# Counting edges by one-hot products: one comparison for all places and one for all pairs of a slot

### What does this kernel compute?

```python
def _conv_per_edge(x_src, edge_attr, edge_sh, Wang, Wlin, W1, b1, W2):
    rad = jax.nn.relu(edge_attr @ W1 + b1) @ W2
    g = edge_sh @ Wang.T
    return x_src * g @ Wlin * rad
...
k = _conv_per_edge(x_src, edge_attr, edge_sh, Wang_k, Wlin_k, W1k, b1k, W2k).reshape(e, H, DK // H)
v = _conv_per_edge(x_src, edge_attr, edge_sh, Wang_v, Wlin_v, W1v, b1v, W2v).reshape(e, H, DV // H)
alpha = jnp.einsum('ehq,qk,ehk->eh', q[dst], Wdot, k)
... (softmax over the edges of a node, weighted sum, residual and layernorm)
for i in range(3):
    agg = jax.ops.segment_sum(x[edge_src], edge_dst, num_segments=n)
    h = x + agg
    ... (two dense layers, batch norm)
```

### What was edited?

The numbers of `lo` and `pair` are kept in bfloat16, each written twice side by side, so that an operand can be read as runs of two neighbours. One tensor_tensor comparison then makes all of `ohl`, and one all of `ohp`: for both pairs of a slot with two, for the one pair otherwise. ScalarE's `places` are gone. `ohl` has 126 columns, of which 125 are used. In slots with one pair the takes stand behind `values`. The branch for a second, residual part of the counts moves from ScalarE's queue to SyncE's; it is not entered with these inputs.

```diff
-        iota_pair = sb("iota_pair", [128, PW], F16)
+        iota_pair = sb("iota_pair", [128, PW], BF16)
...
-            def places(m, k, seen):
-                act.wait_ge(s_counted, m + 1)
-                for t in range(2):
-                    for j in range(JA):
-                        off = act.activation(away[:, t, j, :], iota_p[0:P, :], ACT.Abs, bias=loA[:, bass.ds(2 * m + t, 1), j], scale=-1.0)
...
             def mark(m, k):
                 dve.wait_ge(s_counted, m + 1)
-                for t in range(2):
-                    for j in range(JA):
-                        if k == 0:
-                            dve.tensor_scalar(ohl[:, k, t, j, :], iota_p[0:P, :], loA[:, bass.ds(2 * m + t, 1), j], None, ALU.is_equal)
-                        oh_pair = dve.tensor_scalar(ohp[:, k, t, j, :], iota_pair[0:P, :], pairA[:, bass.ds(2 * m + t, 1), j], None, ALU.is_equal)
-                oh_pair.then_inc(s_marked, 1)
+                dve.tensor_tensor(ohl[:, k, :, :].rearrange("p g (c d) -> p g c d", d=2), twice(iota_pair[:, 0:PL], PL), numbers(lo_twice, m, PL), ALU.is_equal)
+                dve.tensor_tensor(ohp[:, k, :, :].rearrange("p g (c d) -> p g c d", d=2), twice(iota_pair[:, :], PW), numbers(pair_twice, m, PW),
+                                  ALU.is_equal).then_inc(s_marked, 1)
+
+            def marks_of_two(m):
+                dve.wait_ge(s_counted, m + 2)
+                for oh, row, tab, n in ((ohl, iota_pair[:, 0:PL], lo_twice, PL), (ohp, iota_pair[:, :], pair_twice, PW)):
+                    of = tab[:, bass.ds(2 * m, 4), :, :].rearrange("p t j d -> p (t j) d").unsqueeze(2).to_broadcast([P, 4 * JA, n // 2, 2])
+                    numbers = row[0:P, :].rearrange("p (c d) -> p c d", d=2).unsqueeze(1).to_broadcast([P, 4 * JA, n // 2, 2])
+                    marked = dve.tensor_tensor(oh[:, :, :, :].rearrange("p k g (c d) -> p (k g) c d", d=2), numbers, of, ALU.is_equal)
+                marked.then_inc(s_marked, 2)
...
                 one_hot(i, q, g)
-                for m, k, seen in pairs:
-                    mark(m, k)
+                if len(pairs) == 2:
+                    marks_of_two(pairs[0][0])
+                else:
+                    mark(*pairs[0][0:2])
                 if before:
                     drop(before)
                 m, k, seen = pairs[0]
-                take0(m, k)
-                dve.wait_ge(s_radc, done(g))
-                keys(q, g, 0)
-                take1(m, k)
-                keys(q, g, 1)
-                values(i, q)
-                c = chunk_of(g)
-                for m, k, seen in pairs[1:]:
+                if len(pairs) == 1:
+                    dve.wait_ge(s_radc, done(g))
+                    keys(q, g, 0)
+                    keys(q, g, 1)
+                    values(i, q)
+                    c = chunk_of(g)
                     take0(m, k)
-                scores(g, c)
-                for m, k, seen in pairs[1:]:
+                    scores(g, c)
+                    take1(m, k)
+                else:
+                    ... (as before)
```

More of the change, by code:

```diff
@@ L59, in gnn @@
     PW = NB * WA
+    PL = P + P % 2
     GW = 500 // WA
@@ L126, in gnn @@
         eps = sb("eps", [128, 1])
-        one_col = sb("one_col", [128, 1])
         first_dst = sb("first_dst", [1, NCA], I32)
@@ L138, in gnn @@
         keep = mark_mem[0:P, 0:SA]
-        loA, pairA = (mark_mem[0:P, c:c + JA * SA].rearrange("p (s j) -> p s j", j=JA) for c in (SA, SA + JA * SA))
+        lo_twice, pair_twice = (mark_mem[0:P, c:c + JA * SA].bitcast(BF16).rearrange("p (s j d) -> p s j d", j=JA, d=2) for c in (SA, SA + JA * SA))
         dstB = sb("dstB", [P, SB, G])
@@ L174, in gnn @@
         keep_row, junk_row, late_row = (bufP[0:1, 4900 + 2 * SA * n:4900 + 2 * SA * (n + 1)].bitcast(F32) for n in range(3))
-        away = sb("away", [P, 2, JA, P], BF16)
+        ohl = sb("ohl", [P, 2, 2 * JA, PL], BF16)
         q_tail = bufP[:, 9600 - (SB - NC - 1) * QP * DK:9600].rearrange("p (s c) -> p s c", c=QP * DK)
@@ L194, in gnn @@
         h2T = bufR[:, 2 * N:3 * N]
-        ohl = bufR[0:P, 0:500].bitcast(BF16).rearrange("p (k t j c) -> p k t j c", k=2, t=2, j=JA)
-        ohp = bufR[0:P, 500:1500].bitcast(BF16).rearrange("p (k t j c) -> p k t j c", k=2, t=2, j=JA)
+        ohp = bufR[0:P, 500:1500].bitcast(BF16).rearrange("p (k g c) -> p k g c", k=2, g=2 * JA)
         dl = bufR[:, 1500:2000].bitcast(BF16).rearrange("p (k e) -> p k e", k=2)
@@ L265, in gnn @@
         s_gated, s_values, s_k, s_qk, s_alpha = (sem(n) for n in ("s_gated", "s_values", "s_k", "s_qk", "s_alpha"))
-        s_cnt0, s_away, s_placed, s_marked, s_counted, s_taken, s_narrowed, s_dropped = (sem(n) for n in ("s_cnt0", "s_away", "s_placed", "s_marked", "s_counted", "s_taken", "s_narrowed", "s_dropped"))
+        s_cnt0, s_marked, s_counted, s_taken, s_narrowed, s_dropped = (sem(n) for n in ("s_cnt0", "s_marked", "s_counted", "s_taken", "s_narrowed", "s_dropped"))
         s_adj_st, s_adj_res_st = ([sem(f"{n}{k}") for k in range(2)] for n in ("s_adj_st", "s_adj_res_st"))
@@ L404, in put_rest, with puts @@
                 sp.dma_start(adj_res[:, bass.ds(w, 1), :].rearrange("p o c -> p (o c)"), cnt_res_rows[:, k, t, :]).then_inc(s_adj_res_st[k], 16)
[L406 to L409, removed]
-                for t in range(2):
-                    put(w[t], k, t)
-                with sp.If(over_sp["reg"]):
-                    sp.wait_ge(s_dropped, m + 1)
-                    sp.sem_inc(s_pad, 1)
-                    for t in range(2):
-                        put_rest(w[t], k, t)
+            def puts(pairs):
+                for m, k, seen in pairs:
+                    if k == 0:
+                        sp.wait_ge(s_narrowed, m + 3)
+                        sp.sem_inc(s_pad, 1)
+                        w = windows_of(m)
+                        for t in range(2):
+                            put(w[t], k, t)
+                with sp.If(over_sp["reg"]):
+                    for m, k, seen in pairs:
+                        w = windows_of(m)
+                        sp.wait_ge(s_dropped, m + 1)
+                        sp.sem_inc(s_pad, 1)
+                        for t in range(2):
+                            put_rest(w[t], k, t)
                 sp.sem_inc(s_pad, 1)
@@ L471, in slot @@
                 next_loads(i, q, g)
-                for m, k, seen in pairs:
-                    if k == 0:
-                        puts(m, k)
+                if pairs:
+                    puts(pairs)
                 next_row(i, q, g)
@@ L509, in _ @@
             with sp.If(over_sp["reg"]):
+                for m, k, seen in one_pair(IT - 1, 1):
+                    w = windows_of(m)
+                    sp.wait_ge(s_dropped, m + 1)
+                    sp.sem_inc(s_pad, 1)
+                    for t in range(2):
+                        put_rest(w[t], k, t)
                 for k in range(2):
@@ L704, in _ @@
             act.sem_inc(s_narrowed, 2)
-            act.wait_ge(s_flag, 1)
-            over = act.value_load(flag_i[0:1, 0:1], min_val=0, max_val=1)
             def windows_of(m):
@@ L713, in put @@
                 act.dma_start(adj[:, bass.ds(w, 1), :].rearrange("p o c -> p (o c)"), cnt_bf_rows[:, k, t, :]).then_inc(s_adj_st[k], 16)
-            def put_rest(w, k, t):
-                act.dma_start(adj_res[:, bass.ds(w, 1), :].rearrange("p o c -> p (o c)"), cnt_res_rows[:, k, t, :]).then_inc(s_adj_res_st[k], 16)
             def puts(m, k):
@@ L723, in puts @@
                     put(w[t], k, t)
[L724 to L729, removed]
             def narrow(m, k, seen):
@@ L734, in narrow, with slot @@
                 act.copy(cnt_bf[:, k, :, :], cnt[:, k, :, :]).then_inc(s_narrowed, 1)
-            def places(m, k, seen):
-                act.wait_ge(s_counted, m + 1)
-                for t in range(2):
-                    for j in range(JA):
-                        off = act.activation(away[:, t, j, :], iota_p[0:P, :], ACT.Abs, bias=loA[:, bass.ds(2 * m + t, 1), j], scale=-1.0)
[L741 to L746, removed]
+            def slot(i, q, pairs):
                 g = 2 * i + q
@@ L763, in slot @@
                     part1(i + 2, q, g + 4)
-                for m, k, seen in ahead:
-                    if k == 1:
-                        places(m, k, seen)
             act.wait_ge(s_pen_st, 32)
@@ L780, in _ @@
             part2(0, 2)
[L781 to L784, removed]
+            slot(0, 0, [])
+            slot(0, 1, two_pairs(0))
             def turn(i):
                 for q in range(2):
-                    slot(i, q, two_pairs(2 * i + q - 1), two_pairs(2 * i + q + 1))
-            with act.Fori(0, (TWO // 2 - 2) // 2) as h:
+                    slot(i, q, two_pairs(2 * i + q - 1))
+            with act.Fori(0, (TWO // 2 - 1) // 2) as h:
                 turn(2 * h + 1)
                 turn(2 * h + 2)
[L792 to L797, removed]
+            if TWO // 2 % 2 == 0:
+                turn(TWO // 2 - 1)
```

(66 more changed lines are left out.)

### What did one profiled run look like?

How to read it: one execution, slowest core, us unless ns; L and a number is a source line. 1 busy time by engine, 2 the same in 40 slices (tenths; PEclk the granted TensorE clock), 3 DMA queues, 4 the chain that set the end, 5 groups by cost and what they waited for, 6 DMA issues and landing times.

```text
span 2601.2 us, 73299 instructions
## 1 busy us (share of the span) xinstructions
PE 2094.8 (81%) x15819; PEld 1683.0 (65%) x15819; DVE 1911.8 (73%) x5706; ACT 1352.2 (52%) x3011; POOL 1448.7 (56%) x1459
## 2 busy tenths in 40 slices
PE   3158888888888888888888888865599987989895
PEld 2147777777777777777777777755477774444443
DVE  4669999999999999999998777757777774020204
ACT  1048888888888888888887666631200002010101
POOL 4347777777777777777777777720388880000000
PEclk9569999999999999999999999985699998999897
DMA  3445555555555555555555444443377763434331
GB/s 71 48 98 130 133 133 130 130 131 134 132 134 133 132 132 133 134 130 131 136 129 132 116 114 113 117 132 55 111 224 225 224 187 143 161 149 161 140 158 38
DMA packets 392944, 344.16 MB, mean 132 GB/s; under 512 B 284525, under 2 KB 322353, under 8 KB 390192
## 3 DMA queue, kind: packets, MB, share of 16 engines
q1 hardware_dynamic: 250303, 234.58, 32.7%
q0 software_dynamic: 69056, 54.09, 9.0%
q10 hardware_dynamic: 73520, 54.66, 7.3%
HBM read 236.91 MB, written 105.21 MB: 132 GB/s over the span
## 4 chain that ended last, share of the span: by engine, by line
DVE 32%; PE 29%; issue 20%; DVEq 13%; POOL 2%; DMA 1%; ACT 1%; SPq 1%; ACTq 0%; POOLq 0%
PE bank L1113 12%; PE bank L991 7%; DVE bufR L1376 6%; DVE bufR L1388 4%; DVE bufR L1375 4%; DVEq L1557 3%; DVE qk L1358 3%; PE bank L979 2%; DVEq L1376 2%; DVE bufP L1554 2%; PE bank L981 2%; DVE bufA L1338 1%; DVEq L1375 1%; DVE bufR L1383 1%; POOL bufA L583 1%
## 5 line engine op out<-in xcount | busy, mean ns | idle before, releaser
L593 POOL DMA_INDIRECT xg<-in_x_dram,idx_slot x800 | 978.5, 1223 | 419.7 <-PE bank L961 268.0
L979 PE MATMUL bank<-W2c,bufA 128*125 128x192 f32 x1600 | 411.2, 340 | 25.5 <-DVE bufP L1343 24.1
L1376 DVE TENSOR_SCALAR bufR<-iota_pair,mark_mem 125x250 bf16<-125x250 f16 x1424 | 387.8, 315 | 0.0
L991 PE MATMUL bank<-bufR 125*125 125x250 bf16 x1424 | 229.5, 283 | 193.5 <-DVE bufR L1376 106.4
L981 PE MATMUL bank<-Wlv,bufA 128*125 128x128 f32 x1600 | 359.3, 307 | 0.0
L991 PEld LDWEIGHTS bank<-bufR 125*125 125x125 bf16 x1424 | 147.7, 136 | 248.9 <-issue 143.3
L979 PEld LDWEIGHTS bank<-W2c,bufA 128*125 128x125 f32 x1600 | 260.0, 196 | 70.5 <-issue 48.7
L980 PEld LDWEIGHTS bank<-Wlk,bufA 128*125 128x125 f32 x1600 | 292.8, 195 | 0.0
L1079 PE MATMUL bank<-bufA 125*125 125x136 f32 x1792 | 260.4, 290 | 22.1 <-DVE bufP L1554 16.8
L980 PE MATMUL bank<-Wlk,bufA 128*125 128x64 f32 x1600 | 270.6, 252 | 0.0
L636 POOL TENSOR_TENSOR bufA<-bufR,alpha_em 125x544 f32<-125x544 f32 x224 | 247.5, 1111 | 31.5 <-PE bank L1079 21.0
(11 more groups left out here) (232 smaller groups left out, 3945.5 us busy)
## 6 DMA issues: line engine op xcount, KB each, us to landing
v_table<-bufP SPq DMA_DIRECT2D x200, 272.0 KB
bufR<-v_table SPq DMA_DIRECT2D x116, 272.0 KB, 3.0
bufR<-v_table ACTq DMA_DIRECT2D x108, 272.0 KB, 3.0
alpha_em<-adj SPq DMA_DIRECT2D x9, 3125.0 KB, 9.8
bufA<-adj SPq DMA_DIRECT2D x9, 3125.0 KB, 9.9
bufR<-local_dst SPq DMA_DIRECT2D x204, 125.0 KB
adj<-bufR SPq DMA_DIRECT2D x358, 62.5 KB
adj<-bufR ACTq DMA_DIRECT2D x356, 62.5 KB
```

Source lines behind the costliest of these rows:

```text
L593: pool.indirect_dma_start(xg[:, q * G + j, :], None, x, bass.IndirectOffsetOnAxis(ap=idx_slot[:, q, j:j + 1], axis=0)).then_inc(s_x_rows[q ...
L979: pe.matmul(pair_bank(j // 2)[:, j % 2, 0:DK + D], lhsT=hidT[:, q, e], rhs=W2c[:, :], start=True, stop=True)
L991: mm = pe.matmul(bank[4][0:P, t * PW:(t + 1) * PW], lhsT=ohl[:, k, t, j, :], rhs=ohp[:, k, t, j, :], start=(j == 0), stop=(j == JA - 1))
L1376: oh_pair = dve.tensor_scalar(ohp[:, k, t, j, :], iota_pair[0:P, :], pairA[:, bass.ds(2 * m + t, 1), j], None, ALU.is_equal)
```

### What were the times without the change?

| | before |
|---|---|
| median of three runs | 2600.02 us (2594.71 to 2604.07) |
| the profiled execution | 2603.01 us, span 2601.2 us |
| busy over the span | PE 81%, PEld 65%, DVE 73%, ACT 52%, POOL 56% |
| 400 to 1300 us (two pairs to a slot), 900 us | PE busy 425.37 + 339.91 us, DVE 477.88 + 382.87 us |
| 1500 to 1700 us (one pair to a slot), 200 us | PE busy 169.78 us, DVE 149.58 us, POOL 146.64 us |

### What was expected?

VectorE was taken to bind in two-pair slots, its chain running from marks through TensorE's first count to the takes. Sum: 2600 + 22 (later count) - 40 (one-pair slots) + 3 (tables) = 2585 us, range 2545 to 2612.

### Did it help?

Change in run time: +2.1%.

The kernel takes 2655.91 us (2655.15 to 2658.78) where 2585 was predicted: 1.0213 times the time before (95% interval 1.019 to 1.0237), outside the range and on the other side.

What follows compares the result with a forecast made beforehand.

Steps and rivals of the forecast that it cites:

- the busy time taken off VectorE and ScalarE: Two-pair slots: removing comparisons that run while TensorE counts, and ScalarE's share, frees busy time not on the path.
- The price of the comparisons: Two-pair slots: two comparisons, 3,008 elements at an estimated 0.52 ns, half the f32 slope, take 1.56 us.
- the rival of 2830 us: Two-pair slots: comparisons at the f32 rate take 3.4 us instead of 1.74 before the count; chance of slower 0.19.
- The 0.2 us that it took for two starts and the 0.1 us for the signal: Two-pair slots: additions to the comparisons' 1.56 us before the first count, 1.9 us in all.
- 0.14 us a slot: Two-pair slots: the count starts about 0.14 us later because both pairs wait for the last comparison.
- the new wait as 22 us in 156 slots: Two-pair slots: the count's later start, about 0.14 us in each of 156 slots, costs 22 us.
- The term for one-pair slots: 44 one-pair slots: takes behind the values remove VectorE's 1.5 us wait from the path; 0.9 us each, 40 us saved.
- the doubled tables: Whole-kernel sum: doubling the tables costs about 3 us.

### Why was the prediction wrong?

**The main cause.** In slots with two pairs the change put one signal behind the marks of both pairs. The first count on TensorE therefore starts no earlier than before, although VectorE has less to do: the time it no longer works it waits. That alone makes the two-pair slots hardly slower (10 us, below). But TensorE waits more as well, 1.60 us instead of 1.19 in a slot at the full clock, and its granted clock falls, from a mean of 0.978 to 0.922 in these slots. That is where the 54 us come from: with four products, whose result is overwritten, put into TensorE's wait, the changed kernel's TensorE idled 0.93 us in a slot, its clock came back to 0.992, and it took 2588.72 us instead of 2655.91, below the 2604.31 us of the kernel before on the same chip. With the signals given pair by pair it took 2473.42 us, 0.9509 times the time before.

**What was right.** The prediction held that the busy time taken off VectorE and ScalarE in slots with two pairs is not on the path. VectorE's busy time fell from 860.75 to 736.85 us in 900, and slots got longer. The price of the comparisons was right: 672 ns for 1,008 elements and 1,188 ns for 2,000, half the f32 slope, so the rival of 2830 us (comparisons at the f32 rate) fell. The 0.2 us that it took for two starts and the 0.1 us for the signal stood on no row; in a slot measured, the second comparison starts 0.59 us after the first, takes 1.18 us, and the count starts 0.13 us behind its end, 1.90 us in all where 1.9 was predicted. The Trainium skill, "VectorE: DVE Perf Modes", section "The perf-mode tier table (the rule you actually need)", caps a 16-bit comparison of two tensors at twice the f32 rate; these 0.52 ns against 1.04 ns an element agree, although both operands are read as repeated runs of two neighbours.

**Right in size, wrong in place: 0.14 us a slot.** The prediction let each two-pair slot grow by 0.14 us, because the count would start later. In the changed kernel with four more products in TensorE's wait, where every compared slot (10 to 150) has the full clock, a slot takes 7.93 us, against 7.80 us for the slots at full clock of the kernel before: +0.13. But the time from first mark to count is nearly the same (1.84 against 1.81 us), and count to take grew from 0.80 to 0.93 us: on VectorE three short register and semaphore instructions now stand between the count's end and the take, where one did before. That VectorE is idle when the count comes is not enough: with four short comparisons behind one signal it idles as well (0.90 us before the take in a slot), but one such instruction stands there, and count to take is 0.77 us.

**The step that failed.** The sum held TensorE's clock fixed. It took the new wait as 22 us in 156 slots, while these slots grew by 78 us, from 1239.2 to 1317.5 us. The clock was in the profile before, 0.99 in the stretch and 0.93 to 0.96 in the stretches with more waiting, and was not read as something the change could move. With the clock held up by the added products, the two-pair slots take 1248.9 us, 10 us more than before, so about 69 of the 78 us went when the clock came back. Some of that is outside the slow stretches themselves: even the full-clock slots of the changed kernel take 8.16 us and not 7.93. Of these 0.23 us, 0.11 stand in the one-hot comparison in front of the marks (0.37 against 0.26 us from its start to the first mark) and 0.07 between first mark and count; what stretches the one-hot there was not tried. The Trainium skill, "TensorE: Matmul & The Clock Gate", section "What's actually happening", says that a monitor of how busy the engine has been sets its clock; the traces agree as far as 0.92 against 1.00 with nothing but work added in the wait.

**The term for one-pair slots.** The prediction took 40 us off for putting the takes behind the values. Done alone in the kernel before, this saved 39 us (2604.31 to 2565.49; by the traces 43.9 us in the one-pair slots), with the wait gone and a clock that went from 0.94 to 1.00 there. In the changed kernel the one-pair slots gain only 28.6 us. GpSimd sets the pace in both: four gathers and two small differences, back to back, with little but issue gaps. In the changed kernel one of these differences takes 673 ns instead of 434 and a gather 1,265 instead of 1,218, together 0.43 us a slot, against 7.11 - 6.75 = 0.36 us that the slot is longer. The difference is slow where it overlaps VectorE's comparisons of two tensors: in the changed kernel's trace 33 that overlap them by more than 0.2 us take 665 ns on the average, the 158 that touch none 436 ns. No run took the overlap away.

**The sum corrected.** By the traces: +78.3 us in two-pair slots, -28.6 us in one-pair slots, +2.4 us elsewhere (3 were forecast for the doubled tables, on no row; what makes the 2.4 was not looked into), 52.1 us in all. That the forecast of 2585 us lies near the 2588.72 us measured with the added products is partly luck: there the two-pair slots grew by 10 us and not by 22, and the one-pair slots fell by 28.5 us and not by 40. The move of the residual branch from ScalarE to SyncE was not run alone.

**What the signal was worth.** The prediction saw that the first count waits for the first pair's marks only, and that the new kernel makes it wait for both, but priced it against the old marks and not against the new ones. Split by pair, the same new comparisons bring the count from 1.84 us (one signal, TensorE's wait filled, full clock) to 1.16 us behind the first mark, and a slot from 7.93 to 7.18 us, 119.5 us over the 156 slots. The same four short comparisons with one signal behind the last took 2641.72 us instead of 2473.42: the place of the signal, not the form of the comparison, makes that difference.

### What carries over to other kernels?

A merged instruction gives its signal once, and here the first consumer waited for its last element: merge what one consumer takes together, and not what two take one after the other. Before counting on freed busy time, look which wait ends last in the slot; if it is the other engine's, the time comes back as idle time. Where TensorE's granted clock already dips in a profile, price a new wait on TensorE at the lower clock as well, and try it with harmless products in the wait.

### What did the runs show of the hardware?

- The clock is a large term for a small wait: with TensorE idle for 1.60 instead of 1.19 us in a slot at the full clock, the two-pair slots had 205 instead of 55 us at the lower level, and work added to TensorE's wait made the kernel 67 us faster.
- A small f32 difference on GpSimd (125x128) took 673 ns in the one-pair slots of the changed kernel, against 434 ns with VectorE's old comparisons with one tensor. VectorE's 1,000-element comparison of two tensors took 868 ns there. In the kernel with a signal for each pair the same comparison took 891 ns in the 37 cases where it overlaps a tensor instruction of GpSimd, and 671 ns in 313 where only a gather runs beside it. The Trainium skill, "SBUF — State Buffer", section "Who interferes with whom", says that a VectorE instruction with two SBUF inputs contends with a GpSimd instruction that reads SBUF; the numbers agree with it, but no run here took the overlap away.
- Register and semaphore instructions that an engine still has to work through when its wait ends cost time: count to take 0.93 us with three of them, 0.80 us with one (the kernel before), and 0.77 us with one although VectorE idled (four comparisons, one signal).
